# A factorization machine on one core: the opening transfers reordered, the third x tile split in halves

### Which function is being tuned?

```python
B, VOCAB, F = (512, 6250, 64)          # x: 512 x 6250 int32, V: 6250 x 64 fp32
xf = x.astype(V.dtype)
xv = xf @ V
sum_sq = jnp.sum(xv * xv, axis=-1)
sq_sum = xf @ jnp.sum(V * V, axis=-1)
second_order = 0.5 * (sum_sq - sq_sum)
linear = g_bias + xf @ bias
return linear + second_order[:, None]
```

### What does the change do?

ScalarE loads its activation table before it issues any V transfer, and Sync issues all four quarters of V's first third. The bias transfers move from GpSimd's queue to Sync's. GpSimd issues x only when V's first third has landed. The third x tile is loaded, turned, multiplied and checked in two halves. VectorE masks `seen` behind its last transposes, and the 14 idle matmuls are gone.

```diff
+    HALF = ND // 2
-    PIECES = [(t, 0, ND) for t in range(T - 1)] + [(T - 1, 0, 6), (T - 1, 6, 10), (T - 1, 10, ND)]
-    FIRST_PIECE = list(range(T))
+    PIECES = [(t, 0, ND) for t in range(T - 2)] + [(T - 2, 0, HALF), (T - 2, HALF, ND), (T - 1, 0, 6), (T - 1, 6, 10), (T - 1, 10, ND)]
+    FIRST_PIECE = list(range(T - 1)) + [T]
...
-    CHECKS = [(t, 0, ND, [t]) for t in range(T - 1)] + [(T - 1, 0, 6, [T - 1]), (T - 1, 10, ND, [T + 1])]
+    CHECKS = [(t, 0, ND, [t]) for t in range(T - 2)] + [(T - 2, 0, HALF, [T - 2]), (T - 2, HALF, ND, [T - 1]), (T - 1, 0, 6, [T]), (T - 1, 10, ND, [T + 2])]
-    KEEP_WARM = 14
...
         def _(sp):
-            for n in range(NL):
+            load_v(sp, 0, (0, 2, 1, 3))
+            for n in range(1, NL):
                 load_v(sp, n, (0, 1))
+            sp.wait_ge(bias_cleared, 1)
+            load_bias(sp)
             load_odd(sp)
...
-            pool.wait_ge(bias_cleared, 1)
-            load_bias(pool)
+            pool.wait_ge(v_landed[0], V_COUNT)
             load_x(pool, 0)
...
             load_x(pool, 5)
+            load_x(pool, 6)
             cast_odd(2)
...
         def _(act):
-            for n in range(NL):
-                load_v(act, n, (2, 3))
             act.wait_ge(consts_set, 2)
             nc.scalar.activation(table_in[:, :], ones[:, 0:1], ACT.Square).then_inc(table_loaded, 1)
+            for n in range(1, NL):
+                load_v(act, n, (2, 3))
...
+            turn(first + 6)
+            turn(first + 7)
             dve.wait_ge(x_seen, 1)
             nc.vector.tensor_scalar(seen[:, :], seen[:, :], TOP_BITS, None, ALU.bitwise_and).then_inc(masked, 1)
-            turn(first + 6)
-            turn(first + 7)
...
-                if u == LAST_TURN[1]:
-                    for _ in range(KEEP_WARM):
-                        nc.tensor.matmul(gen_ps[:, 0:PARTS * E].rearrange("p (k e) -> p k e", k=PARTS),
-                                         odd_turned[:, t, :, :].rearrange("p g r -> p (g r)"), wall[:, NC - 1, :, 0:E],
-                                         start=True, stop=True)
```

### Where does the old version spend its time?

How to read it: one execution, slowest core, us unless ns; L and a number is a source line. 1 busy time by engine, 2 the same in 40 slices (tenths; PEclk the granted TensorE clock), 3 DMA queues, 4 the chain that set the end, 5 groups by cost and what they waited for, 6 DMA issues and landing times.

```text
span 43.8 us, 693 instructions
## 1 busy us (share of the span) xinstructions
PE 24.0 (55%) x232; PEld 22.4 (51%) x232; DVE 25.4 (58%) x70; ACT 33.3 (76%) x36; POOL 23.4 (53%) x43
## 2 busy tenths in 40 slices
PE   0000000005995000299999499997049999999810
PEld 0000000005990000299998399995049999999500
DVE  2300899999998999990000995000099449399430
ACT  0007999999349995999992999991099999999920
POOL 1699999999999999980000999920020020000000
PEclk9999999999999999999999999999999999999999
DMA  0299999899999999999999999999999999940000
GB/s 0 58 333 260 309 323 231 83 102 106 107 103 109 106 102 110 105 105 109 105 107 107 103 107 107 102 122 97 101 104 103 102 101 97 94 27 15 0 0 2
DMA packets 4917, 4.89 MB, mean 112 GB/s; under 512 B 1559, under 2 KB 4146, under 8 KB 4914
## 3 DMA queue, kind: packets, MB, share of 16 engines
q0 software_dynamic: 3616, 3.24, 79.6%
q1 hardware_dynamic: 818, 0.82, 6.8%
q10 hardware_dynamic: 480, 0.79, 5.7%
HBM read 14.48 MB, written 0.00 MB: 330 GB/s over the span
## 4 chain that ended last, share of the span: by engine, by line
DMA 40%; POOL 29%; ACT 23%; issue 1%; DVE 1%; PE 0%; POOLq 0%; ACTq 0%
DMA x_all<-in_r_x_dram 40%; ACT v_sq L306 23%; POOL x_all L194 13%; POOL wall L247 9%; POOL bias_in L185 3%; POOL bias_in L181 1%; POOL bias_in L182 1%; DVE bias_in L332 1%; PE foreign_ps L509 0%; DVE general L446 0%; POOLq L247 0%; ACTq L305 0%
## 5 line engine op out<-in xcount | busy, mean ns | idle before, releaser
L306 ACT ACTIVATE v_sq<-x_all,minus_half 128x6272 bf16<-128x6272 fp8e4 (+2 forms) x5 | 20.7, 4135 | 3.0 <-DMA x_all<-in_r_x_dram 2.9
L492 PE MATMUL xv_ps<-wall,x_all 128*128 128x195 bf16 x192 | 18.8, 260 | 7.2 <-DVE x_all L378 7.2
L492 PEld LDWEIGHTS xv_ps<-wall,x_all 128*128 128x128 fp8e4 x192 | 17.6, 103 | 8.5 <-issue 5.2
L378 DVE STREAM_TRANSPOSE x_all<-x_all 128x384 uint32<-128x384 uint32 (+2 forms) x20 | 8.3, 468 | 11.1 <-DMA x_all<-in_r_x_dram 11.1
L194 POOL DMA_DIRECT2D x_all<-in_r_x_dram x24 | 13.0, 557 | 0.0
L252 POOL CAST odd_cast<-x_all 128x128 bf16<-128x128 fp8e4 x4 | 1.2, 300 | 11.3 <-DMA x_all<-in_r_x_dram 11.3
L341 DVE TENSOR_TENSOR v_rest<-v_in 128x512 f32<-128x512 f32 (+1 forms) x6 | 5.0, 874 | 3.1 <-DMA v_in<-in_L_rec_V_dram 3.1
L247 POOL TENSOR_TENSOR wall<-v_rest 128x512 bf16<-128x512 f32 (+1 forms) x6 | 6.7, 1140 | 0.1
L479 PE MATMUL g_ps<-g_in,ones 1*128 1x1 f32 x2 | 0.6, 342 | 10.3 <-DMA g_in<-in_L_rec_g_bias_dram 10.3
L479 PEld LDWEIGHTS g_ps<-g_in,ones 1*128 1x128 f32 x2 | 0.5, 305 | 10.3 <-issue 10.3
L347 DVE TENSOR_REDUCE w_sum<-v_sq 128x8 f32<-128x512 f32 (+1 forms) x6 | 4.0, 688 | 0.2 <-ACT v_sq L284 0.2
(11 more groups left out here) (34 smaller groups left out, 14.6 us busy)
## 6 DMA issues: line engine op xcount, KB each, us to landing
x_all<-in_r_x_dram POOLq DMA_DIRECT2D x12, 196.0 KB, 12.2
v_in<-in_L_rec_V_dram ACTq DMA_DIRECT2D x6, 128.0 KB, 4.4
v_in<-in_L_rec_V_dram SPq DMA_DIRECT2D x6, 128.0 KB, 3.8
x_all<-in_r_x_dram POOLq DMA_DIRECT2D x4, 100.0 KB, 15.7
x_all<-in_r_x_dram POOLq DMA_DIRECT2D x4, 64.0 KB, 11.6
x_all<-in_r_x_dram POOLq DMA_DIRECT2D x4, 32.0 KB, 11.3
v_in<-in_L_rec_V_dram SPq DMA_DIRECT2D x4, 8.0 KB, 5.1
bias_in<-in_L_rec_bias_dram POOLq DMA_DIRECT2D x3, 7.0 KB, 5.1
```

The costliest lines, as they stand in the source:

```text
L306: nc.scalar.activation(squares[:, :, lo:hi], x_words[:, t, :, lo // QUAD:hi // QUAD].bitcast(fp8), ACT.Square, bias=minus_half[:, 0:1], ac ...
L378: nc.vector.transpose(turned[:, words[0]], entries[:, words[0]]).then_inc(x_turned_ready, 1)
L492: last = nc.tensor.matmul(xv_ps[t][:, :, :], rows[:, q, :], wall[:, QUAD * d + q, :, 0:E], start=False, stop=(u == LAST_TURN[T - 1] and d ...
```

### How fast was the old version?

| what | value |
|---|---|
| median of 3 runs | 45.49 us (45.46 to 45.67) |
| the profiled execution's own time | 45.62 us |
| its span in the profile | 43.8 us |
| TensorE matmul busy | 24.0 us (55%) |
| VectorE busy | 25.4 us (58%) |
| ScalarE busy | 33.3 us (76%) |
| GpSimd busy | 23.4 us (53%) |
| GpSimd's (software) DMA queue | 79.6% of 16 engines' span |
| chain of waits: transfers of x | 40% |
| chain of waits: `v_sq` of L306 on ScalarE | 23% |

### Faster or slower?

Run time went up by 5.1%.

The changed kernel takes 48.01 us (median of 10 runs, 47.40 to 48.43) where the kernel before takes 45.68 us (median of 10). The ratio is 1.0514, with an interval of 1.0455 to 1.0574. Some executions of both kernels ran in a slower state, some of those of the kernel before with TensorE's granted clock down to 0.93; the ratios leave these executions out, and medians and ranges do not.

The account below looks back on a forecast made before the run. The prediction took the x stream to bound the kernel: 45.49 us, less 0.3 for the earlier flag, plus 0.1 for the halves, gives 45.3 us, range 44.9 to 45.8.

Parts of the forecast that it names:

- The x stream bounds the kernel, and what counts is when its last pieces land: Whole kernel: x transfers move a steady 100 to 110 GB/s from about 8 us until slice 34, whatever the engines do.
- The flag can move to just behind y, 0.3 us: At the end: ScalarE's last check ends about 1.7 us earlier, so the program-closing flag moves from 42.13 towards y's 41.83.
- Halves cost perhaps 0.1 us of the stream: Third x tile: smaller pieces move at lower GB/s, costing perhaps 2% of a tile's 7.5 us, an estimated 0.1 us.
- x is issued perhaps 0.6 us later: Opening: x waits for V's first third, perhaps 0.6 us after 4.08 us; if the stream ends that much later, 45.9 us.
- Bias, V's last rows and g_bias land later, but the engines recover: Early transfers: these land later, but ScalarE and TensorE recover that before the fourth tile; no cost in the sum.
- Dropping the 14 idle matmuls costs nothing, since real ones take their place: TensorE's program: removing the 14 idle matmuls costs nothing, because real matmuls take their place.

### Why was the prediction wrong?

The prediction was 45.3 us, 0.2 us faster, with a range up to 45.8. The measured time is 48.01 us, 5% slower. Two costs of about equal size make most of the difference, and neither was in the sum: x was held back at the start, and the program ends later once TensorE's idle matmuls are gone. Taking the wait of x out of the changed kernel, with the bias back on GpSimd's queue, brought it from 1.051 to 1.029 times the kernel before. Putting the 14 idle matmuls back, with nothing else changed, brought it from 1.051 to 1.026. A third cost, the halves, stood in the sum at too little. The costs are not independent: with only the opening changed the kernel took 1.041 times as long as before, with everything but the opening changed 1.029 times, and these two excesses add up to 0.069, more than the 0.051 of the whole change by a little more than their intervals allow.

**"The x stream bounds the kernel, and what counts is when its last pieces land": held.** The fourth tile's second piece is taken up 1.31 us later than before and the last y column is ready exactly 1.31 us later.

**"The flag can move to just behind y, 0.3 us": the flag did, but the time gained about half of that.** With the third tile in halves the flag is computed at the same moment as y. With the changed opening alone, the third tile whole, it came 0.30 us behind the issue of the store of y. Yet from that issue to the end of the execution it took 3.79 us there, and 3.63 us in the changed kernel with its idle matmuls back, where the flag came 0.11 us ahead of the issue: 0.16 us less. The sum took the flag for what closes the program. Every engine but GpSimd does read it, but Sync also waits for the store of y to land, 1.4 us behind its issue. In the trace of the kernel before ScalarE, which reads the flag, was ready for the closing barrier at 43.61 us and Sync, after that landing, at 43.47; in the changed kernel with the idle matmuls back it was 44.73 and 44.99. So the landing of y ends last as soon as the flag is out of the way.

**"Halves cost perhaps 0.1 us of the stream": too small.** With only the tail of the kernel changed, the stream of x ended 0.50 us later. With the changed opening it ended 0.14 us later with the changed tail than without it, and 0.33 us later when that tail kept the idle matmuls. A 1568-byte packet of a whole third tile took 253 ns and its two halves 140 + 135 ns; for 512 packets on 16 engines this makes an estimated 0.70 us, above all three. The forecast came from the GB/s of whole slices, in which pieces of several sizes are mixed. The halves also give something back: in the changed kernel the store of y was issued 0.15 us sooner than with the changed opening alone (43.17 against 43.32 us), where TensorE went from one group of 24 matmuls to the last without a gap.

**"x is issued perhaps 0.6 us later", named as the way to slower and left out of the sum: the right mechanism, and the issue came four times as late.** x was issued 2.44 us later, because V's first third, on which it waits, came at 6.2 us instead of 4.6. The prediction took the old landing time for the new order. Before, both hardware queues began with the first third. After, all of it sits on Sync's queue, while ScalarE's queue starts at 1.34 us with the second third, which had 16 of its 64 landing signals at 4.2 us, ahead of the first third's 48th (4.7 us) and last (6.2 us). With half of the first third on ScalarE's queue again it came at 5.5 us. The Trainium skill, "DMA: Bandwidth & Descriptors", section "Queues, rings and completion order", says that each transfer engine goes round-robin between the queues that have work. This trace agrees: packets of Sync's queue run from 1.75 to 8.0 us and those of ScalarE's beside them from 2.7 to 6.6 us.

The stream did not end 2.4 us later. Its first packet ran at 7.94 instead of 6.89 us, 1.05 us later, as V's remaining bytes moved in that time. What is lost is 0.1 MB: by 20 us 1,170 KB of x had landed instead of 1,270, about 1 us at 103 KB a us, and the last byte came 0.79 us later than with the old opening and the same tail (40.69 against 39.90 us). The late V itself cost little: with the wait of x taken out, VectorE got V's first third even later, at 6.75 us, and the store of y was issued 0.1 us later than in a kernel with V's old order and the same tail.

**"Bias, V's last rows and g_bias land later, but the engines recover": held.** ScalarE began its checks at 20.20 instead of 17.68 us, and still waited 0.18 us for the last piece of x.

**"Dropping the 14 idle matmuls costs nothing, since real ones take their place": the step that failed outright.** The clock stayed at full rate without them (0.998 granted). But they are also instructions. Every kernel here has two transfers of 16,384 B on an instruction queue, queue 8. With the idle matmuls the second one began at 40 to 43 us, between the last byte of x and y; without them it began only at 45.2 us or later, behind TensorE's last branch (at 44.10 us in the changed kernel). In the profiled executions with them 3.63 to 3.79 us passed from the issue of the store of y to the end, and without them 3.96 to 4.57 us. As many instructions of no use, placed ahead of the first tile, brought the short end back (3.72 us), so it is their number and not their place or their warmth.

The traces also fit a simple account of how the late transfer lengthens the end. In four of the five profiled kernels without idle matmuls, the execution's time is the end of this transfer less 0.23 to 0.24 us (46.69 us beside 46.92, 47.19 beside 47.43, 47.08 beside 47.32, 47.30 beside 47.54), although their spans end 1.4 to 1.8 us ahead of its start. In the kernels with the short end the time is the span and 1.80 to 1.90 us. So the execution seems to end when both are over, the program and this transfer; no run made for this question shows it. The Trainium skill, "Runtime: NRT & Kernel Launch", section "Instruction fetch mechanics", says that an engine's program is refilled in blocks of 16 KiB and that a taken branch to a block not yet there waits for its fetch. The size agrees with the 16,384 B here. The wait does not show as such: TensorE's last branch took 0.36 to 0.37 us in the five kernels without idle matmuls and 0.22 to 0.23 us in the four with them or their stand-ins, but in the changed kernel it was over at 44.46 us, ahead of the transfer's start at 45.20.

What stays open: in the changed kernel itself the store of y landed in 2.2 instead of 1.4 us. Its packets ran as promptly as before, 0.87 us behind the issue, and only the signal of their landing came late, which made the span longer; why is not shown. Nor is it shown why the kernel before lost only about 0.1 us without its idle matmuls in the one execution at full clock (45.75 us). That queue 8 belongs to TensorE is concluded from the fact that only TensorE's instructions differ when its transfer moves.

### What carries over to other kernels?

A transfer that gates another must have its new landing time worked out from the new order on all queues: a queue that carries none of the urgent bytes can take bandwidth from the one that does. Work that looks idle may hold the program's code where it is; when instructions go, compare not only the span but the time from the last store to the end of the execution, and look where the instruction queues' transfers fall. Before an end is called the last, look at everything the closing waits hang on, the landing of the store too. For the price of smaller pieces the time of one packet by its size gave 0.70 us here, which is too much beside 0.14 to 0.50 measured; the rate of a slice gave 0.1, which is too little.

### What was not expected of the hardware?

Transfer engines that count as busy can move little: in the changed kernel the DMA share from 8 to 9 us is 1.02 at 64 GB/s. Without the wait of x, the first packet of x ran just as late (7.95 against 7.94 us), but by 10 us 168 KB had landed instead of 121. So the wait cost rate at the start of the stream, and not the start itself. Slow first packets are no sign of the wait, though: x's first 16 packets took 590 ns on average in the changed kernel and 252 ns with the wait taken out, but 402 ns in the kernel before and 671 ns with the old opening and the new tail, which have no such wait. And 28 TensorE instructions that compute nothing were worth about 1.1 us by the two ratios 1.0514 and 1.0264 of the 45.6 us that the kernel before takes, with intervals that allow 0.5 to 1.8 us; the two profiled executions, 47.57 and 47.00 us, differ by 0.57.
